# Relative bias of an attention block as five Toeplitz products per head, and squares of a gate added on VectorE

### What is the reference?

```python
# relative bias: 16 tiles of 128 rows of v (T = 2048) are 256 "heads" [128 positions, 8 dims];
# single[q, k, head] depends on q - k alone, and batch_pos repeats 16 tables, one for each tile
qm = q.reshape(d_batch * NB_HEADS, q_len, d_head)      # and km, vm: a plain reshape of [rows, 128]
att = softmax(einsum('nqd,nkd->nqk', qm, km))
rel_pos = arange(q_len)[:, None] - arange(q_len)[None, :]
single = rel_bias[_relative_position_bucket(rel_pos)]  # 32 buckets, constant beyond a distance of 128
batch_pos = transpose(tile(single, (1, 1, d_batch)), (2, 0, 1))
att_out = einsum('nqk,nkd->nqd', att + batch_pos, vm)
att_out = att_out.reshape(d_batch, q_len, d) @ Wo.T + bo
...
# gate: two ternary linear layers, each with its input divided by its root mean square
rms = sqrt(sum(x * x, axis=-1)) / sqrt(d)
x_norm = x / (rms + EPS)
```

### What was edited?

The 15 products become five. The values of a group are stored to DRAM and loaded back (`store_values`) with another layout: partition (row mod 8) * 16 + column group, and free index (row div 8, dim), so that a position's distance splits into a block distance of 128 positions and a distance within. One matmul with a reversed identity (`flip`) turns the partitions round, ScalarE copies the result into a padded buffer, and VectorE makes running sums over the blocks. Five matmuls per tile then use Toeplitz matrices of 128x128, read by DMA from a table in DRAM with overlapping rows (`load_toeplitz`, seven buffers). The result is stored to DRAM in the row layout (`store_biased`), loaded once, and added on GpSimd in the last phase. The transposed projection `vT` goes. Loads and stores of the new layout move 32 bytes at a time. In the gate, VectorE adds the four squares before the sum over partitions, so that this sum is one matmul instead of four. The diff, cut:

```diff
-ND = 2 * FAR + 1
-NM = ND * NC
-NREL = 2 * (FAR + 1) * NC - 1
+NREL = 2 * P - 1
+WREL = 5 * P
+TREL = WREL + P - 1
+PADDED = NC + 4
+SLOTS = 7
...
-    biases = [piece for g in range(NG) for piece in [("pad", g)] + [("bias", g, i) for i in range(GT)]]
+    biases = [piece for g in range(NG) for piece in [("flip", g)] + [("bias", g, i) for i in range(GT)]]
...
-    woven, waiting, made = [("tail",)], [("matrix", 0, k) for k in range(4)], 0
-    for piece in order:
-        if piece[0] == "bias":
-            woven += waiting
-            made += 1
-            waiting = [("matrix", made, k) for k in range(4)] if made < NT else []
-        woven.append(piece)
-        if waiting and piece[0] != "bias":
-            woven.append(waiting.pop(0))
-    return woven
+    return [("tail",)] + order
...
-    tm = late("tm", [P, 2, NM, DH], F32)
-    vpad = late("vpad", [P, GT, P + 2 * (FAR - 1)], F32)
-    ppad = late("ppad", [P, GT, P + FAR], F32)
-    spad = late("spad", [P, GT, P + FAR], F32)
+    vpad = late("vpad", [P, GT * DH, PADDED], F32)
+    vsum = late("vsum", [P, GT * DH, PADDED], F32)
+    vrest = late("vrest", [P, GT * DH, PADDED], F32)
+    inside = late("inside", [P, GT * DH, PADDED], F32)
...
+        def store_values(g):
+
+            sp.wait_ge(*dve_m.at(f"v{g}"))
+            tiles = slice(g * GT, (g + 1) * GT)
+            sp.dma_start(keep["v_rows"][tiles].rearrange("n t f -> t n f"),
+                         keep["v"][:, g * GT * NC:(g + 1) * GT * NC, :].rearrange("p (n c) d -> p n (c d)", n=GT)).then_inc(v_stored, 16)
+            sp.wait_ge(v_stored, 16 * (g + 1))
+            if g >= 2:
+                sp.wait_ge(*pe_m.at(f"flip{g-2}"))
+            for i in R4:
+                sp.dma_start(vlin[:, g % 2, i, :].rearrange("p (b d) -> p b d", d=DH),
+                             keep["v_rows"][g * GT + i].rearrange("(b t) (c d) -> (t c) b d", b=NC, d=DH)).then_inc(v_loaded[g % 2], 16)
+
+        def load_toeplitz(n):
+
+            if n >= SLOTS:
+                sp.wait_ge(*pe_m.at(f"bias{(n-SLOTS)//GT}.{(n-SLOTS)%GT}"))
+            sp.dma_start(toeplitz[:, n % SLOTS, :], bass.AP(keep["rel_table"].tensor, n * TREL, [[1, P], [1, WREL]])).then_inc(toep_loaded[n % SLOTS], 16)
+
+        def store_biased(g):
+
+            sp.wait_ge(*act_m.at(f"biased{g}"))
+            for i in R4:
+                sp.dma_start(keep["biased_rows"][g * GT + i].rearrange("(b t) (c d) -> (t c) b d", b=NC, d=DH),
+                             keep["biased"][:, g, i]).then_inc(keep["biased_stored"], 16)
 
...
-        for f in range(NC):
-            start = NC - 1 - f
-            sp.dma_start(keep["bias"][f * DH:(f + 1) * DH], keep["rel_table"][:, start:start + NM].partition_broadcast(DH)).then_inc(bias_loaded, 16)
+        for n in range(SLOTS):
+            load_toeplitz(n)
         expert_weights(2)
         store_parts(0)
+        store_values(0)
         expert_weights(3)
         sp.wait_ge(parts_stored, 64)
         store_parts(1)
+        store_values(1)
         sp.wait_ge(*pe_m.at(f"down{NG-1}"))
         load_rows(sp, keep, 0, 0, False, peak_loaded)
         sp.wait_ge(zero_stored, 48)
         store_parts(2)
+        store_values(2)
         sp.wait_ge(*pe_m.at(f"kd{NG-1}.{GT-1}"))
         sp.wait_ge(*dve_m.at(f"w{NG-1}.{GT-1}"))
         for j in range(2):
...
+        for n in range(SLOTS, SLOTS + GT):
+            load_toeplitz(n)
         store_parts(3)
+        store_values(3)
+        for n in range(SLOTS + GT, NT):
+            load_toeplitz(n)
+        for g in range(NG):
+            store_biased(g)
...
-                    pe.wait_ge(*act_m.at(f"vT1{g-1}"))
+                    pe.wait_ge(*dve_m.at(f"x1T{g-1}"))
...
-                mm(OUT[:], w["l1"][:, 2, :], xn1T[:], start=True, stop=True).then_inc(*pe_m.ends(f"vT{g}"))
...
-                pe.wait_ge(*dve_m.at(f"sq3{g}"))
-                for i in R4:
-                    for k in range(NF):
-                        ins = mm(GATE[:, 4 * i:4 * i + 4], gsq[:, k, i * P:(i + 1) * P], c["ones"][:, 0:4], start=(k == 0), stop=(k == NF - 1))
+                pe.wait_ge(*dve_m.at(f"add3{g}"))
+                for i in R4:
+                    ins = mm(GATE[:, 4 * i:4 * i + 4], gsq[:, 0, i * P:(i + 1) * P], c["ones"][:, 0:4], start=True, stop=True)
...
+        def flip(g):
+
+            if g == 0:
+                pe.wait_ge(late_loaded, 16 * len(late_loads))
+            else:
+                pe.wait_ge(*act_m.at(f"biased{g-1}"))
+            pe.wait_ge(v_loaded[g % 2], 16 * GT * (g // 2 + 1))
+            mm(BIAS[:], c["flip"][:], vlin[:, g % 2].rearrange("p n f -> p (n f)"), start=True, stop=True).then_inc(*pe_m.ends(f"flip{g}"))
+
         def bias_product(g, i):
 
+            n = g * GT + i
             out = BIAS[:, i * P:(i + 1) * P]
-            pe.wait_ge(*act_m.at(f"tm{g*GT+i}.3"))
+            pe.wait_ge(toep_loaded[n % SLOTS], 16 * (n // SLOTS + 1))
             if i == 0:
-                pe.wait_ge(*dve_m.at(f"suf{g}"))
-                if g:
-                    pe.wait_ge(*act_m.at(f"bvT{g-1}"))
-            for n in range(ND):
-                dist = n - FAR
-                if dist == -FAR:
-                    vals = spad[:, i, FAR - 1:FAR - 1 + P]
-                elif dist == FAR:
-                    vals = ppad[:, i, 0:P]
-                else:
-                    vals = vpad[:, i, FAR - 1 - dist:FAR - 1 - dist + P]
-                ins = mm(out, tm[:, i % 2, n * NC:(n + 1) * NC, :].rearrange("p c d -> p (c d)"), vals, start=(n == 0), stop=(n == ND - 1))
+                pe.wait_ge(*act_m.at(f"vpad{g}"))
+                pe.wait_ge(*dve_m.at(f"vrest{g}"))
+            dims = slice(i * DH, (i + 1) * DH)
+            for apart, buf, first in ((0, vpad, 2), (1, vpad, 1), (-1, vpad, 3), (2, vsum, 0), (-2, vrest, 3)):
+                ins = mm(out, toeplitz[:, n % SLOTS, (apart + 2) * P:(apart + 3) * P], buf[:, dims, first:first + NC], start=(apart == 0), stop=(apart == -2))
             ins.then_inc(*pe_m.ends(f"bias{g}.{i}"))
...
+                if k:
+                    own(f"sq{k}{g}")
+                    v.tensor_tensor(gsq[:, 0, :], gsq[:, 0, :], gsq[:, k, :], ALU.add).then_inc(*dve_m.ends(f"add{k}{g}"))
...
-        def pad(g):
-
-            dve.wait_ge(*act_m.at(f"vT1{g}"))
+        def running_sums(g):
+
+            dve.wait_ge(*act_m.at(f"vpad{g}"))
             if g:
                 dve.wait_ge(*pe_m.at(f"bias{g-1}.{GT-1}"))
-            v.tensor_copy(vpad[:, :, FAR - 1:FAR - 1 + P], keep["vT"][:, g * GW:(g + 1) * GW].rearrange("p (t f) -> p t f", t=GT)).then_inc(*dve_m.ends(f"pad{g}"))
-            own(f"pad{g}")
-            for i in R4:
-                ins = v.tensor_tensor_scan(ppad[:, i, FAR:], c["ones"][:], vpad[:, i, FAR - 1:FAR - 1 + P], 0.0, ALU.mult, ALU.add)
-            ins.then_inc(*dve_m.ends(f"scan{g}"))
-            own(f"scan{g}")
-            for i in R4:
-                ins = v.tensor_scalar(spad[:, i, 0:P], ppad[:, i, FAR:], -1.0, ppad[:, i, FAR + P - 1:FAR + P], ALU.mult, ALU.add)
-            ins.then_inc(*dve_m.ends(f"suf{g}"))
+            else:
+                dve.wait_ge(*pool_m.at("inside"))
+            flat = lambda buf: buf[:].rearrange("p s b -> p (s b)")
+            v.tensor_tensor_scan(flat(vsum), flat(inside), flat(vpad), 0.0, ALU.mult, ALU.add).then_inc(*dve_m.ends(f"vsum{g}"))
+            own(f"vsum{g}")
+            v.tensor_tensor(vrest[:], vsum[:, :, PADDED - 1:PADDED].broadcast_to((P, GT * DH, PADDED)), vsum[:], ALU.subtract).then_inc(*dve_m.ends(f"vrest{g}"))
 
...
-                act.wait_ge(*pe_m.at(f"vT{g}"))
-                a(keep["vT"][:, g * GW:(g + 1) * GW], OUT[:], ACT.Identity, bias=w["l1b"][:, 2:3]).then_inc(*act_m.ends(f"vT1{g}"))
...
-        def matrix(n, q):
-
-            if n >= 2 and q == 0:
-                act.wait_ge(*pe_m.at(f"bias{(n-2)//GT}.{(n-2)%GT}"))
-            for k in (2 * q, 2 * q + 1):
-                ins = nc.scalar.mul(tm[:, n % 2, :, k], bias[:, n, :], mask[:, k:k + 1])
-            ins.then_inc(*act_m.ends(f"tm{n}.{q}"))
...
+            elif piece == "flip":
+                g, = at
+                act.wait_ge(*pe_m.at(f"flip{g}"))
+                if g == 0:
+                    act.wait_ge(*pool_m.at("cleared"))
+                nc.scalar.copy(vpad[:, :, 2:2 + NC].rearrange("p (n d) b -> p n d b", d=DH),
+                               BIAS.rearrange("p (n b d) -> p n d b", n=GT, d=DH)).then_inc(*act_m.ends(f"vpad{g}"))
             elif piece == "bias" and at[1] == GT - 1:
-                act.wait_ge(*pe_m.at(f"bias{at[0]}.{GT-1}"))
-                nc.scalar.copy(keep["vT"][:, at[0] * GW:(at[0] + 1) * GW], BIAS[:]).then_inc(*act_m.ends(f"bvT{at[0]}"))
-            elif piece == "matrix":
-                matrix(*at)
+                g = at[0]
+                act.wait_ge(*pe_m.at(f"bias{g}.{GT-1}"))
```

(76 more changed lines are left out.)

### Where does the old version spend its time?

One profiled execution on the slowest core, in us unless ns is written; L12 is line 12 of the kernel. 1 busy time (PEld: TensorE's weight loads), 2 busy tenths in 40 slices (PEclk: granted clock), 3 DMA queues, 4 the chain that ended last, 5 costly groups with the idle time before them and its releaser, 6 DMA issues. The chain is left out here.

```text
span 1396.4 us, 23512 instructions
## 1 busy us (share of the span) xinstructions
PE 1217.7 (87%) x7228; PEld 580.1 (42%) x7228; DVE 930.2 (67%) x1352; ACT 778.4 (56%) x1466; POOL 140.1 (10%) x251
## 2 busy tenths in 40 slices
PE   4998999996877666999998999998999989999943
PEld 2887878884665555222222222221222212222232
DVE  3534545465344444788886888886888868888845
ACT  1343353534325542677776777766777767777710
POOL 3131312201001001000000000000000000000032
PEclk9999999997768887899998999998999999999975
DMA  4040111021400100331242043212313320441201
GB/s 112 1 89 1 31 24 32 17 25 23 46 3 1 23 1 2 33 33 15 22 33 35 3 32 34 22 18 31 26 18 26 33 31 6 33 34 18 18 4 30
DMA packets 114862, 35.61 MB, mean 25 GB/s; under 512 B 101311, under 2 KB 114543, under 8 KB 114734
## 3 DMA queue, kind: packets, MB, share of 16 engines
q1 hardware_dynamic: 114734, 33.99, 20.6%
HBM read 29.14 MB, written 4.83 MB: 24 GB/s over the span
## 5 line engine op out<-in xcount | busy, mean ns | idle before, releaser
L1666 DVE TENSOR_REDUCE mxp<-ps 128x1 f32<-128x1024 f32 x524 | 623.1, 1220 | 132.8 <-PE ps L1547 132.5
L1649 ACT ACTIVATE prob<-ps 128x512 f32<-128x512 f32 x1024 | 532.8, 605 | 180.9 <-PE ps L1557 180.8
L1557 PE MATMUL ps<-qb,kb 75*128 75x512 bf16 x1027 | 322.4, 391 | 17.9 <-ACT prob L1649 14.4
L1597 PE MATMUL ps<-prob,vh 128*32 128x512 f32 x2048 | 276.2, 612 | 0.0
L1545 PE MATMUL ps<-kb,qb 64*128 64x512 bf16 x524 | 206.6, 395 | 21.9 <-DVE mxp L1666 15.9
L1547 PE MATMUL ps<-ks,qs 64*128 64x512 bf16 x524 | 206.7, 395 | 0.0
L1545 PEld LDWEIGHTS ps<-kb,qb 64*128 64x128 bf16 x524 | 48.5, 93 | 336.6 <-issue 246.4
L1557 PEld LDWEIGHTS ps<-qb,kb 75*128 75x128 bf16 x1027 | 76.4, 97 | 174.0 <-ACT prob L1649 86.9
L1053 DVE TENSOR_REDUCE mxp<-ps 128x1 f32<-128x1024 f32 x32 | 39.2, 1224 | 84.5 <-PE ps L751 84.5
L1159 ACT COPY lv<-ps 128x512 f32<-128x512 f32 (+1 forms) x96 | 52.6, 550 | 76.1 <-PE ps L568 76.0
L1736 POOL CAST nms<-nmT 16x128 bf16<-16x128 f32 x17 | 4.8, 283 | 721.6 <-DVE nmT L1672 721.6
(11 more groups left out here) (270 smaller groups left out, 1191.0 us busy)
## 6 DMA issues: line engine op xcount, KB each, us to landing
qb<-qk_parts SPq DMA_DIRECT2D x162, 32.0 KB
kb<-qk_parts SPq DMA_DIRECT2D x162, 32.0 KB
qs<-qk_parts SPq DMA_DIRECT2D x144, 32.0 KB
ks<-qk_parts SPq DMA_DIRECT2D x144, 32.0 KB
qk_parts<-qkparts SPq DMA_DIRECT2D x16, 192.0 KB, 3.0
bias<-rel_table SPq DMA_DIRECT2D x16, 120.0 KB
w1e<-in_ffn_w SPq DMA_DIRECT2D x8, 176.0 KB, 2.6
w3e<-in_ffn_w SPq DMA_DIRECT2D x8, 176.0 KB, 2.7
```

The costliest lines, as they stand in the source:

```text
L1557: return mm(ps[:, EB + (j * NU + u) % ER, :], kb[j][0:KR, kt * P:(kt + 1) * P], qb[j][0:KR, q0:q0 + 512], start=True, stop=True)
L1597: ins = mm(ps[32 * n:32 * n + VW, OB, :], vh[:, j, kt, :], prob[:, v % RING, n, :], start=(v % HV == 0), stop=(v % HV == HV - 1))
L1649: nc.scalar.activation(prob[:, u // QUAD % RING, u % QUAD, :], ps[:, EB + (j * NU + u) % ER, :], ACT.Exp).then_inc(*act_s.ends(f"e{j}.{u}"))
L1666: return v.tensor_reduce(mxp[:, h % 2, f, pair:pair + 1], ps[:, bank:bank + 2, :].rearrange("p a t -> p (a t)"), AX.X, ALU.max)
```

### What were the times without the change?

| | before |
|---|---|
| median of 3 runs, us | 1398.66 (1396.85 to 1399.06) |
| the profiled execution: time, us | 1398.18 |
| its span, us | 1396.4 |
| mean granted TensorE clock | 0.926 |
| PE / DVE / ACT / POOL busy, us | 1217.7 / 930.2 / 778.4 / 140.1 |
| DMA packets | 114862, 101311 of them under 512 B |

### Did it help?

Change in run time: -3.9%.

| | before | changed |
|---|---|---|
| median, us | 1397.76 (1395.24 to 1399.06, 4 runs) | 1343.95 (1339.77 to 1345.95, 4 runs) |
| ratio of the times | | 0.9613, 95% interval 0.9583 to 0.9643 |
| span of the profiled execution, us | 1396.4 | 1343.9 |
| mean granted TensorE clock | 0.926 | 0.914 |
| PE / DVE / ACT / POOL busy, us | 1217.7 / 930.2 / 778.4 / 140.1 | 1171.0 / 938.1 / 714.2 / 146.1 |

The kernel is 53.8 us faster, and all of it lies ahead of the barrier: that comes 53.5 us earlier, and what follows takes as long as it did.

What follows compares the result with a forecast made beforehand. TensorE's fixed list was taken to set the end of the first phase's tail. Savings less new flips and waits left 57 us; less 6 us for DMA and the last phase, 51 us: 1347 us, between 1308 and 1394 us.

Steps and rivals of the forecast that it cites:

- TensorE's fixed list of work: First phase's tail, some 206 us before the attention's barrier: TensorE's list sets the end; VectorE's 12 new adds fit its waits.
- 160 bias products fewer: TensorE's list in the first phase's tail: 80 products instead of 240, at 0.30 us a product, save 48 us.
- sum over partitions: Gate's sum on TensorE in the first phase's tail: 20.9 us falls to a quarter, saving 16 us.
- wait for ScalarE's matrices: First phase's tail: the 10.3 us in which a tile's first product waits for ScalarE's matrices go.
- flips, and waiting for copy and running sums: First phase's tail: four flips add 5 us; TensorE's stops through ScalarE's copy and VectorE's sums add 12 us.
- DMA queue and the last phase: Group 3's loads, stores ahead of the attention's maxima, and GpSimd's add in the last phase: 6 us charged in all.
- 12 us of new waiting for copy and running sums: First phase's tail: TensorE stands still from flip through copy and two running sums, 3 us a group, 12 us in all.
- The DMA danger: Stores before the attention: pieces cost one and a half times 40 ns, drain 123 us, delay the maxima; time 1435 us.

### Why the time fell as forecast, and which sizes were wrong

The forecast was 1347 us and the time was 1343.95 us. The main cause is that the stage ahead of the attention goes by TensorE's fixed list of work, and the change took 48.5 us of TensorE's work out of it (167.90 to 119.44 us busy from 320 us on) and 5.0 us of its standing still (57.9 to 52.9 us); the barrier in front of the attention came 53.5 us earlier, at 492.3 instead of 545.8 us, and the 850 us behind it stayed. That mechanism was the forecast's. Most of its terms had the wrong size, and that the sum came out only 3 us off is luck in part, because the errors nearly cancelled:

| term | forecast, us | measured |
|---|---|---|
| 160 bias products fewer | -48 | 41.9 us less of TensorE's time; of the whole time 24 (taken back alone) to 27 us (done alone) |
| sum over partitions | -16 | 14.4 us less of TensorE's time; 11.1 us of the whole time |
| wait for ScalarE's matrices | -10.3 | 11.3 us of the stage when done alone; up to 16.8 us of the stage once the products are short, with what else the change does |
| flips, and waiting for copy and running sums | +17 | 4.1 us of flips (seven of their eight records), less 2.8 us of the transposed projection that goes, which the forecast left out; no more waiting than before |
| DMA queue and the last phase | +6 | about 3.5 us |

- **The products' term failed in its price: 48 us forecast, 24 to 27 us measured.** Part of it is arithmetic: it took 0.30 us a product, from adding groups that overlap; asked for by line, the 240 products had TensorE for 67.94 us, 0.28 us each, and the 80 that are left take 0.33 us each. The larger part is that work taken off a list with waits is not all gained. With every product made three times over in the changed kernel, so that TensorE had 240 again, each added product took 0.22 us. The products took 34.6 us more, but the stage only 19.8 us and the kernel 23.6 us (its median; the execution with these rows was 4 us faster than that). They filled 5.8 us of waits, and TensorE's other work took 9.1 us less, at a mean granted clock of 0.83 (a mean over the two levels of 1.2 and 2.4 GHz) instead of 0.73. The other way round, the peaks' scores and the gate's two layers, which the change leaves alone, took 63.3 us before and 69.9 us in the changed kernel, at a granted clock of 0.79 and 0.73. An execution with the changed kernel's own list of TensorE (the one with ScalarE's copies put back, told below) had 0.79, 64.4 us for those groups, and 6.8 us less of work beside the products than the changed kernel. Against that one the products made thrice filled 8.9 us of waits and took only 2.2 us off the other work. So how much of the 9.1 us belongs to the fuller list is not settled.
- **A stop in TensorE's work cost clock here.** Behind a wait of 4.78 us the same two matmuls for the peaks took 1.03 instead of 0.60 us, and the same six records of products 1.49 instead of 0.84 us, at a granted clock of 0.50 instead of 1.00. The Trainium skill says in "TensorE: Matmul & The Clock Gate", section "HAM oscillation — how this bites in real kernels", that a wait between pieces of work can drop TensorE to the low clock, so that the next piece starts slow; these rows agree.
- **The sum's term was right in TensorE's work and left out a wait.** The sums fell from 20.9 to 6.5 us, but they now wait for an add behind the last square: 13.8 us instead of 10.0. With four matmuls and no adds put back the kernel took 1355.08 us, 11.1 us more.
- **The wait for ScalarE's matrices was sized as it stood, and short products make it longer.** It stood at 10.3 us in the profile. With the matrices built only for the first two tiles and nothing else changed, the stage was 11.3 us shorter; that kernel took 22.8 us less in all, but most of the rest lies behind the barrier, where its edit changes nothing, and stays open. With the kernel before cut to five products a tile and the matrices still waited for, TensorE stood behind ScalarE's copies for 17.8 us: the shorter the products, the sooner it asks for the next matrix. That kernel took 1370.06 us, 27.0 us less than before; from there to the changed kernel it is another 26.1 us, of which 11.1 are the sums. The other 15.0 us are the matrices and what else the change does, which no run took apart.
- **It was the wait, not ScalarE's load.** With ScalarE's 128 copies put back into the changed kernel, and TensorE not waiting for them, it took 1342.16 us, no more than without them.
- **The 12 us of new waiting for copy and running sums did not come.** The kernel before had stops of the same kind: its peaks waited 18.0 us for VectorE, and two of these waits, of 4.5 and 3.8 us, stand right behind such sums; those of the changed kernel wait 16.8 us. The forecast charged the new stop and did not take off the old one.
- **The DMA danger did not come.** The forecast's strongest case against itself was that a small piece costs one and a half times 40 ns of a DMA engine, so that the stores drain for 123 us with the attention's maxima behind them. While stores of 32 bytes alone were moving, a packet took 7.2 ns (6,852 of them, 76.7% of 16 engines for 4 us); all added packets together took a mean of 11.6 ns. The engines were done with the stores by about 494 us, and the maxima were sent at 496.0 us. Their two DMAs were issued 1.43 us apart, as before (1.42 us). The Trainium skill says in "DMA: Bandwidth & Descriptors", section "Queues, rings and completion order", that each DMA engine takes the pieces of a queue in their order; by that the maxima would have waited had stores been left, and the 1.43 us show that none were. What remains of the term: the last stores were issued until 491.7 us, 1.3 us behind ScalarE's last work; the first scores came 0.7 us later behind the barrier; and the last phase, where GpSimd now adds (1.26 us) instead of copying (0.63 us), took 65.8 us instead of 64.3.

### What carries over to other kernels?

Where one engine works through a fixed list, ask the profile for its busy time by line in that stage, and price work taken off it lower than its share: here products that took 41.9 us less were worth 24 to 27 us, as some of the waits that they had filled came open; how much a lower clock of the rest took is not settled here. A long product and the wait for its matrix hide each other, so price a wait as it will be after the other cut, and set a new wait against the one that stood in its place. A packet's price must come from packets of its size.

### What was not expected of the hardware?

- Packets of 32 bytes were cheap: 7.2 ns of a DMA engine each where they were alone on the queue, and a mean of 11.6 ns over the 68,672 added packets, against 40 ns for those of the kernel before. Four loads of 2,048 pieces each kept the issuing queue 3.84 us.
- The mean granted clock of the stage differed by more than the list explains: 0.73 and 0.79 in two executions whose TensorE list is the same, with 119.44 and 110.79 us of busy time for it. A time read from one execution of such a stage is uncertain by several us.
